# Second half of a pre-norm attention and feed-forward layer: squares one unit later, a third buffer for the own rows, paced weight reloads, four FC1 blocks moved ahead, plain stores at the end

## The diff under test

The variance of a tile (`squares`) is taken one unit later in the program's order in the first FC1, and the last slot's `Ln` and `Exp` come after that FC1 (`rstd2`). Tile 14 gets a buffer of its own (`xae`), loaded before the first FC1; tile 15 goes to the buffer of tile 12. The first twelve loads of `wpT`, issued together before, are each put behind a GELU of the first FC1. Four blocks of FC1(1) stand ahead of FC2(0). The last group no longer adds to `y` in HBM by an accumulating transfer: `y` is read back early, the projection's bias is added to it, and `finish` adds the product and stores plainly from the sync engine's queue; its last accumulator is cut into two halves of 256 columns.

```diff
--- before.py
+++ after.py
@@ -278,7 +278,9 @@
     acs = [const(f"acs{i}", [128, 4], F32) for i in range(2)]
     bnh = at("bnh", [128, 12], F32, R3 + 25664)
     nmf = at("nmf", [128, 4, 16], F32, R3 + 77056)
-    junk2 = [at(f"junk2{i}", [128, D], BF16, o) for i, o in enumerate((R3 + 45312, R3 + 67840))]
+    junk2 = [at(f"junk2{i}", [128, D], BF16, o) for i, o in enumerate((R3 + 45312, R3 + 30720))]
+    xae = at("xae", [128, D], F32, R3 + 65792)
+    yt = [at(f"yt{i}", [128, D], F32, R3 + 8192 + 4096 * i) for i in range(2)]
     smn = at("smn", [128, 2], F32, R3 + 77056 + 320)
     xsum = const("xsum", [128, 16, 2], F32)
     nm2 = const("nm2", [128, 16], F32)
@@ -884,13 +886,15 @@
         oTs = [oTb, oTa]
         oT_tok = {}
         xa_tok = {}
-        xa_free = [xr_free[0], xr_free[1]]
+        xa_free = [xr_free[0], xr_free[1], []]
+        xa_buf = [xr[0], xr[1], xae]
+        xa_at = [t % 2 for t in range(14)] + [2, 0]
         xm_tok = {}
         ab2_tok = {}
 
         def load_xa(t):
-            k = t % 2
-            xa_tok[t] = dma("gpsimd", f"xa{k}", xr[k], xown[128 * t:128 * t + 128, :], after=xa_free[k])
+            k = xa_at[t]
+            xa_tok[t] = dma("gpsimd", f"xa{k}", xa_buf[k], xown[128 * t:128 * t + 128, :], after=xa_free[k])
 
         load_xa(0)
         load_xa(1)
@@ -909,13 +913,13 @@
                 ps, orow, brow[:, 512 * hf:512 * hf + 512], start=False, stop=True), after=[t_bo, t_ones])
             if i == 7:
                 oT_free[s % 2] = tk
-            xx = xr[k][:, 512 * hf:512 * hf + 512]
+            xx = xa_buf[k][:, 512 * hf:512 * hf + 512]
             tx = op("vector", lambda E: E.scalar_tensor_tensor(
                 out=xx, in0=ps, scalar=1.0, in1=xx, op0=ALU.mult, op1=ALU.add,
                 accum_out=xsum[:, t, hf:hf + 1]), after=[tk, xa_tok[t]])
             o_free[i % 2] = tx
             if hf == 1:
-                xm_tok[t] = dma("gpsimd", f"xm{k}", y_out[128 * t:128 * t + 128, :], xr[k], after=[tx])
+                xm_tok[t] = dma("gpsimd", f"xm{k}", y_out[128 * t:128 * t + 128, :], xa_buf[k], after=[tx])
                 ta = op("vector", lambda E: E.tensor_scalar(
                     out=nm2[:, t:t + 1], in0=xsum[:, t, 0:1], scalar1=xsum[:, t, 1:2], scalar2=-1.0 / D,
                     op0=ALU.add, op1=ALU.mult), after=[tx])
@@ -929,20 +933,25 @@
             while sq_todo:
                 t, k, ta = sq_todo.pop(0)
                 tq = op("scalar", lambda E, t=t, k=k: E.activation(
-                    out=junk2[t // 8], in_=xr[k], func=ACT.Square, bias=nm2[:, t:t + 1], accum_out=ssq[:, t:t + 1]),
-                    after=[ta, sq_prev["tok"], sel_free[0] if t > 7 else None] + xr_free[2])
+                    out=junk2[t // 8], in_=xa_buf[k], func=ACT.Square, bias=nm2[:, t:t + 1], accum_out=ssq[:, t:t + 1]),
+                    after=[ta, sq_prev["tok"], wst_free[3] if t > 7 else None] + xr_free[2])
                 sq_prev["tok"] = tq
                 xa_free[k] = [xm_tok[t], tq]
-                if t + 2 < 16:
-                    load_xa(t + 2)
-                if t % 4 == 3:
-                    c = slice(t - 3, t + 1)
-                    tl = op("scalar", lambda E, c=c: E.activation(
-                        out=b2[:, c], in_=ssq[:, c], func=ACT.Ln, bias=epsc, scale=1.0 / D), after=[tq])
-                    tl = op("scalar", lambda E, c=c: E.activation(
-                        out=a2[:, c], in_=b2[:, c], func=ACT.Exp, scale=-0.5), after=[tl])
-                    ab2_tok[t // 4] = op("vector", lambda E, c=c: E.tensor_tensor(
-                        out=b2[:, c], in0=nm2[:, c], in1=a2[:, c], op=ALU.mult), after=[tl])
+                n = 15 if t == 12 else t + 2
+                if n < 14 or t == 12:
+                    load_xa(n)
+                if t % 4 == 3 and t < 15:
+                    rstd2(t // 4)
+
+        def rstd2(s):
+
+            c = slice(4 * s, 4 * s + 4)
+            tl = op("scalar", lambda E: E.activation(
+                out=b2[:, c], in_=ssq[:, c], func=ACT.Ln, bias=epsc, scale=1.0 / D), after=[sq_prev["tok"]])
+            tl = op("scalar", lambda E: E.activation(
+                out=a2[:, c], in_=b2[:, c], func=ACT.Exp, scale=-0.5), after=[tl])
+            ab2_tok[s] = op("vector", lambda E: E.tensor_tensor(
+                out=b2[:, c], in0=nm2[:, c], in1=a2[:, c], op=ALU.mult), after=[tl])
 
         def scores(s, m):
             M = 32 * (s + 1)
@@ -1099,10 +1108,9 @@
                     x2_turn(0, 1)
         bg_end = [wst_free[0], wst_free[1], wst_free[3]] + uq_free[0] + uq_free[1]
         x2_load(1, 0)
-        for c in range(8):
-            load_wp(c, [sT_free["tok"]])
-        for c in range(8, 12):
-            load_wp(c, [oT_free[0], rT_free[0], rT_free[1], eT_free[0], eT_free[1]])
+        xa_free[2] = [eT_free[1], sel_free[0]]
+        load_xa(14)
+        wp_after = [[sT_free["tok"]]] * 8 + [[oT_free[0], rT_free[0], rT_free[1], eT_free[0], eT_free[1]]] * 4
 
 
         fbank = [psV, psS, psO, psT, psY[:, 0:512], psY[:, 512:1024]]
@@ -1120,9 +1128,9 @@
         y_tok = {}
         late = {}
 
-        def fc1(g, hooks):
+        def fc1(g, hooks, part=range(NE)):
             xqT = xqTs[1 if g == 1 else 0]
-            for e in range(NE):
+            for e in part:
                 b = e % 4 if g else e % 2 + 4 * (e // 2 % 2)
                 ps = fbank[b][:, 0:256]
                 tk = None
@@ -1203,6 +1211,17 @@
                                  ob[k], after=[tk], add=True)
                 ob_free[k] = [y_tok[k]]
 
+        yt_tok = {}
+
+        def finish(a, ps, lo, n, t):
+
+            u, col = a // 2, 512 * (a % 2) + lo
+            tk = op("vector", lambda E: E.tensor_tensor(
+                out=ob[a][:, lo:lo + n], in0=ps[:, 0:n], in1=yt[u][:, col:col + n], op=ALU.add),
+                after=[t, yt_tok[u]] + ob_free[a])
+            y_tok[a] = dma("sync", f"ye{a}", y_out[128 * (14 + u):128 * (15 + u), col:col + n],
+                           ob[a][:, lo:lo + n], after=[tk])
+
         t_bp = None
         for g in range(NGRP + 1):
             if g < NGRP:
@@ -1213,7 +1232,10 @@
 
                 if g == 0:
                     for i in range(8):
-                        hook(1 + 3 * i, lambda i=i: (o_unit(3, i), squares()))
+                        hook(1 + 3 * i, lambda i=i: (squares(), o_unit(3, i)))
+                    hook(25, squares)
+                    for c in range(12):
+                        hook(2 * c, lambda c=c: load_wp(c, wp_after[c] + [gelu_tok[max(0, 2 * c - 2)]]))
                 if g + 1 < NGRP:
                     hook(4, lambda g=g: x2_norm(g + 1, 0))
                     hook(6, lambda g=g: x2_quant(g + 1, 0))
@@ -1228,8 +1250,10 @@
                     hook(20, lambda g=g: x2_load(g + 2, 0))
                 if g >= 2:
                     hook(10, lambda g=g: residual(g - 2, (2, 3)))
-                fc1(g, {e: (lambda fs=fs: [f() for f in fs]) for e, fs in hooks.items()})
+                fc1(g, {e: (lambda fs=fs: [f() for f in fs]) for e, fs in hooks.items()},
+                    range(4 if g == 1 else 0, NE))
                 if g == 0:
+                    rstd2(3)
                     fbank_free[2:4] = o_free
                     f2_free[2:4] = [[fbank_free[4]], [fbank_free[5]]]
                     o_end = oT_free[1]
@@ -1243,6 +1267,7 @@
                 for c in range(4):
                     h_quant(g, c)
             if g == 0:
+                fc1(1, {}, range(4))
                 for c in range(4, 8):
                     h_quant(0, c)
                 for c in range(4):
@@ -1262,15 +1287,32 @@
                 if g == NGRP - 1:
                     ob_free[2:4] = [[hq_tok[(g, 7)]], [hq_tok[(g, 7)]]]
                     residual(g - 1, (2, 3))
+                    f2_end = f2_free[0]
+                    y_last = [y_tok[a] for a in range(4)]
                     f2_free[:] = [[t] for t in fbank_free[:4]]
+                    for u in range(2):
+                        yt_tok[u] = dma("sync", "xt", yt[u], y_out[128 * (14 + u):128 * (15 + u), :],
+                                        after=[xm_tok[14 + u], hq_tok[(g, 7)], x2_n[15]])
+                    for u in range(2):
+                        yt_tok[u] = op("vector", lambda E, u=u: E.tensor_tensor(
+                            out=yt[u], in0=yt[u], in1=bpb, op=ALU.add), after=[yt_tok[1]])
             else:
 
-                for a in range(4):
+                for a in range(3):
                     for e in range(NE):
                         f2_tok[a] = fc2_mm(g - 1, e, a)
-                    residual(g - 1, (a,))
-
-        Q.wait("sync", [y_tok[k] for k in range(4)])
+                    finish(a, f2_last[a], 0, 512, f2_tok[a])
+                for part, ps in enumerate((f2_last[3], f2[0])):
+                    for e in range(NE):
+                        t = op("tensor", lambda E, e=e, part=part, ps=ps: E.matmul(
```

(8 more changed lines are left out.)

## The computation

```python
def layernorm(x, eps=1e-5):
    m = mean(x, -1); v = var(x, -1)
    return (x - m) / sqrt(v + eps)

def block_quant(v, m_bits=3, bk=32):        # along the last dim, 32 elements share an exponent
    e = floor(log2(max(abs(v) in the block)))
    scale = exp2(e - m_bits)
    return round(v / scale) * scale

def attn(x):       # x [2, 8192, 1024]; 16 heads of 64; keys and values: 128 means of 64 tokens
    q = x @ Wq + bq
    k, v = summary(x) @ Wk + bk, summary(x) @ Wv + bv
    return softmax(q @ k.T / 8, where the summary has ended) @ v @ Wo + bo

def ffn(x):        # 1024 -> 4096 -> 1024
    h = gelu(block_quant(x) @ block_quant(w_fc).T + b_fc)
    return block_quant(h) @ block_quant(w_proj).T + b_proj

x = x + attn(layernorm(x))
x = x + ffn(layernorm(x))
```

## Where the time went without the edit

| what | value |
|---|---|
| time, median of three runs (lowest, highest) | 965.12 us (962.59, 1049.84) |
| time of the profiled execution | 961.86 us |
| its span on the slowest core (all cores) | 960.3 us (953.6 to 960.3) |
| TensorE busy over the span | 758.9 us, 79% |
| VectorE busy | 682.5 us, 71% |
| ScalarE busy | 405.4 us, 42% |
| GpSimd busy | 85.0 us, 9% |
| chain that ended last, largest shares | PE 56%, DMA 14%, DVE 14%, issue 7%, ACT 6% |
| TensorE busy, 510 to 530 us and 530 to 550 us | 6.45 and 18.79 of 20 us |
| granted TensorE clock there | 0.72 and 0.86 of full speed |
| TensorE busy, 550 to 930 us | all but 0.57 us, in each stretch at 1.00 |
| DMA busy share, 470 to 490 us | 1.06 of 16 engines, 307 GB/s |

### One profiled run, no edit

One profiled execution on the slowest core, in us unless ns is written; L12 is line 12 of the kernel. 1 busy time (PEld: TensorE's weight loads), 2 busy tenths in 40 slices (PEclk: granted clock), 3 DMA queues, 4 the chain that ended last, 5 costly groups with the idle time before them and its releaser, 6 DMA issues.

```text
span 960.3 us, 13703 instructions; the slowest of 8 cores (953.6 to 960.3 us)
## 1 busy us (share of the span) xinstructions
PE 758.9 (79%) x4566; PEld 417.4 (43%) x4566; DVE 682.5 (71%) x1090; ACT 405.4 (42%) x655; POOL 85.0 (9%) x133
## 2 busy tenths in 40 slices
PE   0147668645577879757894899999999999999996
PEld 0012223213222323212553486758486675848542
DVE  1687887786667887875446699988969596985820
ACT  2466887673264754545433062406042240604100
POOL 3021221000100010001000000000010000001011
PEclk9978798785655876877897899999999999999999
DMA  8999999898923564635985011503131140313042
GB/s 211 237 230 244 233 242 223 206 219 203 258 99 128 193 216 164 203 84 155 291 213 154 1 48 22 99 13 65 44 65 47 23 88 10 58 22 45 1 55 33
DMA packets 60021, 123.57 MB, mean 129 GB/s; under 512 B 22440, under 2 KB 28720, under 8 KB 55856
## 3 DMA queue, kind: packets, MB, share of 16 engines
q0 software_dynamic: 22960, 55.85, 29.3%
q1 hardware_dynamic: 36992, 66.84, 23.1%
HBM read 111.40 MB, written 25.17 MB: 142 GB/s over the span
## 4 chain that ended last, share of the span: by engine, by line
PE 56%; DMA 14%; DVE 14%; issue 7%; ACT 6%; SPq 1%; DVEq 0%; ACTq 0%; POOL 0%; POOLq 0%
PE psX L1176 10%; PE psY L1176 10%; PE psOT L1130 10%; PE psV L1130 6%; PE psS L1130 5%; DMA xs<-xoth 5%; PE psOT L905 4%; DMA wst<-wfc_in 3%; DVE uq L455 2%; DMA gat<-gat 2%; DVE wfcT L455 2%; PE psY L707 1%; PE psOT L1176 1%; DMA xr<-xown 1%; DMA wpq_scr<-uq 1%
## 5 line engine op out<-in xcount | busy, mean ns | idle before, releaser
L1176 PE MATMUL psX<-wpT,hq 128*128 128x512 bf16 x448 | 134.6, 382 | 6.7 <-DVE hq L1167 6.7
L1176 PE MATMUL psY<-wpT,hq 128*128 128x512 bf16 x448 | 134.3, 382 | 0.0
L1141 DVE TENSOR_REDUCE hpart<-h 128x256 f32<-128x1024 f32 x56 | 107.8, 1925 | 16.5 <-ACT h L1134 16.4
L1134 ACT ACTIVATE h<-psV,bfc 128x256 f32<-128x256 f32 x64 | 30.3, 474 | 200.6 <-PE psV L1130 183.4
L1130 PE MATMUL psOT<-xqT,wfcT 128*128 128x256 bf16 x896 | 107.1, 273 | 0.6 <-ACT h L1134 0.6
L707 PE MATMUL psY<-lnT,WA 128*128 128x512 bf16 x256 | 68.7, 419 | 43.7 <-ACT qT L718 17.7
L1130 PEld LDWEIGHTS psOT<-xqT,wfcT 128*128 128x128 bf16 x896 | 87.6, 98 | 10.9 <-issue 0.8
L1163 DVE TENSOR_TENSOR hq<-h,hM 128x1024 bf16<-128x1024 f32 x64 | 78.0, 1219 | 1.0 <-DVE hM L1154 0.2
L1130 PE MATMUL psV<-xqT,wfcT 128*128 128x256 bf16 x512 | 68.8, 279 | 2.6 <-DMA xqT<-xq 2.6
L1176 PEld LDWEIGHTS psX<-wpT,hq 128*128 128x128 bf16 x448 | 44.0, 98 | 58.9 <-issue 8.2
L1134 ACT ACTIVATE h<-psOT,bfc 128x256 f32<-128x256 f32 x112 | 53.0, 473 | 38.6 <-PE psOT L1130 38.6
(11 more groups left out here) (145 smaller groups left out, 1201.6 us busy)
## 6 DMA issues: line engine op xcount, KB each, us to landing
xr<-xown POOLq DMA_DIRECT2D x32, 512.0 KB, 7.6
wst<-wfc_in SPq DMA_DIRECT2D x16, 1024.0 KB, 8.9
wst<-wpj_in SPq DMA_DIRECT2D x16, 1024.0 KB, 10.5
xs<-xoth POOLq DMA_DIRECT2D x24, 512.0 KB, 14.4
wpq_scr<-uq SPq DMA_DIRECT2D x16, 512.0 KB, 10.4
y<-xr POOLq DMA_DIRECT2D x16, 512.0 KB, 4.1
xt<-y SPq DMA_DIRECT2D x16, 512.0 KB, 4.1
wpT<-wpq_scr SPq DMA_DIRECT2D x16, 512.0 KB, 11.5
```

Source lines behind the costliest of these rows:

```text
L1134: fbank_free[b] = op("scalar", lambda E, e=e, ps=ps: E.activation(out=h[:, e, :], in_=ps, func=ACT.Gelu, bias=bfc[:, e:e + 1]), after=[tk, ...
L1141: tr_ = op("vector", lambda E, c=c, dst=dst: E.tensor_reduce(out=dst, in_=h[:, 4 * c:4 * c + 4, :].rearrange("p e t -> p t e"), axis=AXX, ...
L1176: return op("tensor", lambda E: E.matmul(ps.rearrange("p (c n) -> p c n", n=64), hq[r][:, e % 4, 128 * u:128 * u + 128], wpT[:, 8 * hf:8 * ...
```

## Measured

Faster: a run takes 2.4% less time than it did.

| what | before | after |
|---|---|---|
| time, median of four runs | 965.07 us | 941.48 us (940.69 to 942.29) |
| ratio, 95% interval | | 0.9755 [0.9728, 0.9782] |
| profiled span, slowest core | 960.3 us (core 1) | 939.5 us (core 3) |
| mean of the eight cores' spans | 955.8 us | 937.1 us |
| stretch from the first FC1 matmul to the end of half of FC2(0) and four blocks of FC1(1), mean over the cores | 88.0 us | 74.9 us |

Ratios leave out slow executions of the kernel before, such as the one of 1049.84 us. The stretch is read from TensorE's timeline of each core. In the changed kernel the four blocks lie inside it: on core 3 it is 536.82 - 458.60 = 78.2 us. In the kernel before they follow it, so their 3.5 us are added: on core 1, 547.23 - 461.71 + 3.5 = 89.0.

The account below looks back on a forecast made before the run. The prediction took TensorE, almost always busy from 550 us to the last matmul, as the bound, so earlier savings count. From about 964 us, 18 at the joints and 4 at the end gave 942 us, range 934 to 953.

Parts of the forecast that it names:

- That time saved ahead of 550 us reaches the end: From 550 us to the last matmul TensorE is almost always busy at full clock, so earlier savings reach the end.
- 18 us at the joints: TensorE's three idle stretches before 550 us: savings of 4.5 + 11 + 3.5 = 19, less about 1.
- less about 1 for new small waits: Deduction from the 19 us saved ahead of 550 us: new small waits would cost about 1 us.
- 11 us for the later squares: FC1's 8.49 us wait for a GELU, laid to tile 15's square: 8.5 us saved, 11 with its low clock.
- 4.5 us for tile 14: Output unit's 1.99 us wait for a psum bank, from tile 14's load: 2 us saved, 4.5 with low clock.
- 3.5 us for the four blocks: Four FC1(1) blocks fill half of FC2(0)'s 6.66 us wait, saving 3.5 us; the low clock behind may stay.
- the old 6.66 us: TensorE's idle stretch before the change where FC2(0) waits for the first quantized piece.
- About 4 us at the end: From last matmul to span end: 9.3 us before, estimated 5.5 with a half-width add and plain store, gaining about 4.
- The slower outcome named: Late w_proj loads and transposes hold FC1(1)'s four blocks; FC2(0) starts some 25 us later, about 968 us; slower: chance 0.03.
- 22 us for both together: The forecast's two savings: 18 us at the joints ahead of 550 us and about 4 at the program's end.

## Looking back

### Why the prediction was right in its sum and wrong in its terms

The time fell from 965.07 to 941.48 us, ratio 0.9755 [0.9728, 0.9782], where 942 was forecast. There are two causes. TensorE's idle time between the start of the first FC1 and the first part of FC1(1) fell from 17.9 to 7.5 us (mean over the cores), and with the low clock behind the long waits that stretch fell from 88.0 to 74.9 us. And the end of the program, from the last add on, fell from 9.2 to 2.5 us. With the accumulating stores alone put back the kernel took 949.90 us (ratio 0.9851); with the old place of the squares and of the four FC1 blocks put back together it took 951.53 us (ratio 0.9884).

- **That time saved ahead of 550 us reaches the end: held.** Behind the stretch TensorE is again busy to the last matmul (on the slowest core 20.00 us of 20 in all but one window from 530 to 930 us), and stretch, end and a start of the first FC1 that was 1.2 us later add up to the fall of the mean span, 18.7 us: 13.2 + 6.65 - 1.2 = 18.65.
- **18 us at the joints (4.5 for tile 14, 11 for the squares, 3.5 for the blocks, less 1): too much, 13.2.** The step that failed is "less about 1 for new small waits". The new waits are 7.1 us: 5.2 for the transposed input of FC1(1), 1.9 for the last w_proj loads. Removing stalls from the first FC1 brought TensorE to these data before they had landed. The transpose was issued 0.4 us behind the last paced load in the same queue and took 10.3 us instead of 5.6 (means over the cores); with the loads unpaced it took 4.8 us and the wait for it was 0.2 us. The low clock came with the waits: 0.55 and 0.50 behind the two on the slowest core.
- **11 us for the later squares: the stall was real, its worth was not.** The stall is gone, and with the old order alone it came back with 6.2 us. But the stretch then grew by only 2.9 us and the ratio by 0.0026, within the intervals, because the waits for transfers shrank by 6.6 us at the same time. A stall in front of a late transfer is worth only what it sticks out beyond it. Nor is the stall the square's alone, as the forecast had it: 3.2 us of it are the last `Ln` and `Exp` with two table loads on ScalarE, which were moved too, and the two moves were not run apart.
- **4.5 us for tile 14: right wait, one cure too few.** The forecast credited the tile's own buffer alone. With the tile back in an old buffer, and nothing else changed, the stretch was the same (74.6 us) and TensorE never waited for this eviction; with the loads unpaced as well, the tile's load came late again, and TensorE idled 3.5 us for it on average. The pacing of the w_proj loads, to which the forecast gave no gain, cures this wait as well.
- **3.5 us for the four blocks: about right.** Put back behind FC2(0), the stretch grew by 2.8 us and the ratio by 0.0067. The wait that they fill was not the old 6.66 us but 7.9 on average, part of it tile 15's store.
- **About 4 us at the end: too little, 6.65.** The forecast estimated an end of 5.5 us from a plain transfer that lands in 4.1; it was 2.5. The last store landed in 1.7 us instead of 3.9, as the forecast would have it in kind. What it missed is the barrier that closes the program: 3.9 us when an accumulating store from GpSimd had gone out last, 0.2 after, and 3.9 again with that store put back. The Trainium skill, page "DMA: Bandwidth & Descriptors", section "SWDGE vs HWDGE vs iDMA", says that accumulating in a transfer needs GpSimd's queue, and a plain one can go from the sync engine. The rows agree: `POOLq` with 256 KB before and `SPq` with 128 KB after. No run had a plain store from GpSimd, so whether it is the accumulation or the queue that costs the 3.9 us stays open.
- **The slower outcome named (late loads and transposes hold the four blocks of FC1(1), and FC2(0) behind them): right mechanism, small size.** It was priced at 25 us beyond the count; it cost 7.1 us of waits and some low clock.

So the forecast of 22 us for both together was made of a term 5 us too high and one almost 3 too low, and on the mean core 18.7 us were gained. That the time fell by 23.6 and came within 1 us of 942 is luck: in the profiled executions the slowest core stood 4.5 us above the mean of the cores before (it began the first FC1 at 461.7 us, the mean core at 458.4) and 2.4 after, and the median time before lay 3.2 us above the profiled one, after 0.5. Of the 13.2 us of the stretch, squares and blocks together account for 6.8 and the tile's buffer and the pacing together for 1.8; the remaining 4.6 us appear only when both pairs are put back, which is the kernel before but for the stores at the end. How they divide was not run, and each of these figures carries the scatter of some 1.5 us that two executions with the same stretch showed.

### What to carry to other kernels

Before adding up the stalls that a change removes, ask when the data for the work behind them land: a stall in front of a late transfer is partly cover for it, and a load that is paced into a transfer queue can end up right in front of the transfer that the next stage waits for. Put parts back singly and in pairs: two parts that cure the same wait both look worthless alone. At the end of a program count not only the store's landing but the wait at the closing barrier too, and compare the ways in which the last results can go out: here a plain store from the sync engine's queue instead of an accumulating one from GpSimd took the barrier from 3.9 us to 0.2.

### What was not expected of the hardware

- A program whose last transfer was an accumulating store from GpSimd ended 3.9 to 4.0 us after that store had landed, on each of the eight cores of the kernel before, and 3.9 again with these stores alone put back; with plain last stores from the sync engine's queue the same barrier took 0.2 us on each core.
- A transpose of the same size from the same queue landed after 8.8 us on average (5.5 to 14.9) where one paced w_proj load of 512 KB stood right in front of it, and after 5.5 (4.0 to 8.8) where it did not: 48 cores of six kernels and 24 cores of three. A load of `xt` stood ahead of it in either case.
- TensorE's granted clock was at the lower level for part of the time behind a wait of only 1.99 us (0.66 in the 5 us behind it in the kernel before, core 1, with 1.00 in the 7.6 us after that), while behind one of 3.35 us on core 0 it stayed at 1.00:

```profile
497.00:502.00 5.00, 4.76 (x17) 1.89 (x17) 2.96 (x5) 1.68 (x4) 1.07 (x2) 0.66 0.46 143
502.00:509.60 7.60, 7.54 (x57) 5.42 (x57) 5.05 (x7) 2.87 (x6) 0.00 (x0) 1.00 0.11 44
```

```profile
490.40:495.40 5.00, 3.18 (x17) 1.49 (x17) 2.94 (x5) 1.69 (x4) 1.07 (x2) 1.00 0.42 144
```
